# Token numbers ranked and scattered group by group, and a first group that starts its own way, in a decoder layer with routed experts

## The chip, the cores and the metric

The kernel runs on one core of a Trainium2 chip. That core has five engines with instruction queues of their own: TensorE (PE, with its weight loads shown as PEld), VectorE (DVE), ScalarE (ACT), GpSimd (POOL) and SyncE (SP), which here only issues DMAs. The metric is the device time of one call in microseconds (us), the median of three runs.

## The reference

One decoder layer over 32 sequences of 128 tokens with 256 features, in fp32. Cut to what matters here:

```python
x = x + mamba(_layernorm(x))              # in-projection, 4-tap causal convolution, silu, x_dbl, dt,
                                          # scan over 128 steps with 16 states for 512 channels, gate, out-projection
x = x + cross_attention(ctx, _layernorm(x), mask)         # 8 heads; its output bias is b_xo
x = x + ffn(_layernorm(x))

def ffn(x):                               # 4096 tokens, 8 experts
    logits = x @ gate_w
    top_id = argmax(logits)
    xs = x * sigmoid(max(logits))
    act = silu(xs @ rt_gate[e]) * (xs @ rt_up[e])
    routed = (act @ rt_down[e])[top_id]   # each token goes to the one expert of its largest logit
    return swiglu(x, sh_gate, sh_up, sh_down) + routed
```

## The kernel before, in words

The work is cut in 8 groups of 4 sequences (512 tokens). A first part, `phase_a`, does everything but the routed experts. Its heart is a loop of 512 slots, 64 per group: in a slot POOL multiplies one tile of `u`, ACT takes one exponential into `dA`, DVE runs one scan (128x512), PE transposes one result, and DVE adds it to `acc` seven slots later. Around this skeleton five tables (`PE_SLOT`, `ACT_SLOT`, `DVE_SLOT`, `POOL_SLOT`, `SP_SLOT`) say in which slot each other step of a group is issued on each engine. An engine executes its queue strictly in order. A step's `SHIFT` says whether it runs one window ahead of its group's scan (the convolution, `xb`, `cv`, `xc`), in the same window or one behind (attention, shared FFN, routing). So the first group's convolution lies ahead of the first scan with nothing beside it, and the last group's attention and FFN lie behind the last scan.

Ahead of the loop, `setup` loads 13 weights, waits for all of them, scales them, and only then does the loop's code begin, whose first act is to load x of group 0 (`xin`). Its layer norm runs as `m1` and `v1` on ACT (sums and sums of squares), `ln1` on POOL, `n1` on ACT; then `t1` and `xb` on PE (transposes and in-projection, one bank per block of 128 channels). The convolution takes four scaled copies from ACT (`xb`, L673 and L677) and three additions on POOL (`cv`, L892); the silu is two ACT instructions (`th`) and one on POOL (`xc`, L896). When all four blocks `xc2` are ready, PE makes `xd`, ACT copies it, SP sends its B rows to DRAM and back, and `dt` and `dx` follow; then the first scan can run.

Behind the loop, `route_and_run_experts` has two blocks. The first reads the one-hot rows `oh` of all 4096 tokens back from DRAM and works out where each token goes: counts by matmul, a chain of small DVE instructions (`link` waits for each before the next), three large ones (L1085 to L1091) and 32 accumulating matmuls (L1039) that turn positions into the table `slot`, token numbers by tile of 128. There are 39 tiles, each of tokens of one expert. The second block runs over the tiles j. PE: transpose x of tile j+1, gate of j, transpose the activation of j-1, up of j, down of j-1. POOL, in this order: gather x of tile j+3 (an indirect DMA by `slot`, as soon as PE has transposed tile j), wait for `y_read` of j, wait for `added` of j-1, then scatter tile j into `out` with an addition. Rings of three hold x and y.

## Time and profile before

| | us |
|---|---|
| median of 3 runs | 1623.7 (1622.49 to 1624.25) |
| the profiled execution: its time | 1621.81 |
| the profiled execution: its span | 1620.1 |

| engine | busy us | share of the span |
|---|---|---|
| PE | 1315.6 | 81% |
| DVE | 1191.5 | 74% |
| POOL | 1090.8 | 67% |
| ACT | 923.6 | 57% |

The span is the stretch from the first to the last record of the profile; the time of that execution has 1.7 us more around it. Shares of the whole span are means over stages that have different limits: in the page's 40 slices (40.5 us each) DVE stands at 9 tenths in slices 3 to 29 and at 1 to 4 in the last ten, while POOL goes from 8 or 9 to 1 to 4 at the same place. The stages have to be read apart: the start up to the first scan (0 to 72.75), the loop of slots (to about 1197), the last group's attention and FFN (to 1323.8), the routing block (to 1362.7), and the experts (to the end).

### The profile page before, as it was taken

To read this page: it belongs to the slowest core of one execution; us is meant where nothing else is said; L and a number is where in the kernel's file an instruction comes from. 1 tells how busy PE (TensorE), PEld (TensorE's weight loads), DVE (VectorE), ACT (ScalarE), POOL (GpSimd) and SP (SyncE) were. 2 spreads that over 40 slices of the span, in tenths; PEclk is the share of its full clock that TensorE was granted. 3 is DMA by queue.
4 is the path that set the end of the run, shared out by engine and by line. 5 is a ranking of instruction groups with operands and counts; after the bars stand their busy time and mean duration, and the time that the engine had idled before them with its cause. 6 is when DMAs were issued, how large, how long until landed. Compare 5 with 4: busy or idle time off the path is not lost. (4 is left out here: it accounts for less than half of the span.)

```text
span 1620.1 us, 23456 instructions
## 1 busy us (share of the span) xinstructions
PE 1315.6 (81%) x6718; PEld 874.9 (54%) x6718; DVE 1191.5 (74%) x1695; ACT 923.6 (57%) x2151; POOL 1090.8 (67%) x932
## 2 busy tenths in 40 slices
PE   2266696998799789969978997997797566999996
PEld 1143474566467456646745664574564435555554
DVE  0199999999999999999999999999961142222331
ACT  3566569857956885796588569647624400222221
POOL 1699989898888989888797988877631001434342
PEclk9667799999999999999999998998998575999999
DMA  5111210211112121112202110221109000222221
GB/s 155 40 40 40 78 43 31 79 64 34 48 54 73 34 73 53 47 37 69 71 28 80 40 59 21 73 67 33 53 28 323 1 30 13 42 43 42 44 46 26
DMA packets 66347, 91.42 MB, mean 56 GB/s; under 512 B 10256, under 2 KB 37904, under 8 KB 66224
## 3 DMA queue, kind: packets, MB, share of 16 engines
q1 hardware_dynamic: 58736, 79.70, 15.4%
q0 software_dynamic: 7488, 10.23, 3.8%
q8 instruction: 59, 0.97, 0.2%
q14 instruction: 64, 0.52, 0.1%
HBM read 75.75 MB, written 14.16 MB: 55 GB/s over the span
## 5 line engine op out<-in xcount | busy, mean ns | idle before, releaser
L918 POOL TENSOR_TENSOR shared<-shared 128x512 f32<-128x512 f32 x512 | 641.6, 1276 | 60.4 <-DVE shared L820 54.0
L820 DVE TENSOR_TENSOR_SCAN shared<-bank,shared 128x512 f32<-128x512 f32 x512 | 621.1, 1213 | 19.2 <-ACT bank L704 15.2
L704 ACT ACTIVATE bank<-shared,a_neg 128x508 f32<-128x508 f32 x512 | 359.7, 706 | 157.3 <-DVE shared L820 157.0
L566 PE MATMUL bank<-ident,shared 128*128 128x128 f32 x2048 | 326.9, 293 | 101.9 <-DVE acc L827 88.2
L566 PEld LDWEIGHTS bank<-ident,shared 128*128 128x128 f32 x2048 | 257.0, 151 | 238.7 <-DVE shared L820 135.3
L827 DVE SCALAR_TENSOR_TENSOR acc<-bank,c_tok,acc 128x512 f32<-128x512 f32 x480 | 350.1, 729 | 15.5 <-PE bank L566 14.1
L1122 POOL DMA_INDIRECT out<-e_y,slot x39 | 61.9, 1587 | 139.5 <-DVE e_y L1235 136.6
L892 POOL TENSOR_TENSOR shared<-shared 128x508 f32<-128x508 f32 (+2 forms) x96 | 109.6, 1142 | 18.0 <-ACT shared L677 14.2
L625 ACT ACTIVATE sc<-bank,s_nmax 128x128 f32<-128x128 f32 x256 | 92.6, 390 | 36.8 <-DVE s_nmax L772 36.8
L1197 ACT ACTIVATE e_xT<-e_bank 128x256 f32<-128x256 f32 x39 | 15.0, 384 | 164.5 <-PE e_bank L1136 164.5
L1225 DVE SCALAR_TENSOR_TENSOR e_act<-e_th,e_bank 128x512 f32<-128x512 f32 x39 | 26.8, 688 | 106.5 <-ACT e_th L1208 106.5
L415 PE MATMUL bank<-ident,sc 128*128 128x128 f32 x256 | 46.1, 310 | 60.4 <-ACT sc L634 57.1
L634 ACT ACTIVATE sc<-sc,s_rec 128x128 f32<-128x128 f32 x256 | 89.6, 445 | 0.0
L843 POOL TENSOR_SCALAR s_rs<-s_mv 128x4 f32<-128x4 f32 x16 | 3.7, 233 | 121.1 <-DVE s_mv L730 121.1
L410 PE MATMUL bank<-shared,w_in 128*128 128x512 f32 x128 | 76.1, 712 | 8.8 <-ACT sc L625 8.0
L1153 PE MATMUL e_bank<-shared,e_xT 128*128 x156 | 77.6, 621 | 4.4 <-issue 4.2
L410 PE MATMUL bank<-xn1T,w_in 128*128 128x512 f32 x128 | 73.9, 693 | 7.0 <-ACT sc L625 7.0
L1170 PE MATMUL e_bank<-shared,e_actT 128*128 x312 | 73.8, 379 | 0.8 <-ACT e_actT L1214 0.8
L1160 PE MATMUL e_bank<-shared,e_xT 128*128 x156 | 74.2, 598 | 0.0
L1170 PEld LDWEIGHTS e_bank<-shared,e_actT 128*128 128x128 f32 x312 | 59.2, 190 | 25.2 <-issue 19.2
L415 PEld LDWEIGHTS bank<-ident,sc 128*128 128x128 f32 x256 | 32.2, 157 | 70.8 <-issue 66.1
L1001 POOL DMA_INDIRECT e_x<-xs,slot x39 | 38.8, 995 | 46.0 <-DVE slot L1104 31.2
(175 smaller groups left out, 2330.9 us busy)
## 6 DMA issues: line engine op xcount, KB each, us to landing
shared<-b_rows SPq DMA_DIRECT2D x128, 256.0 KB, 3.2
ctx_at<-in_ctxT SPq DMA_DIRECT2D x8, 1024.0 KB, 6.8
shared<-in_x SPq DMA_DIRECT2D x8, 512.0 KB, 3.8
x<-in_x SPq DMA_DIRECT2D x8, 512.0 KB, 4.0
xs<-xn SPq DMA_DIRECT2D x8, 512.0 KB, 3.2
out<-x SPq DMA_DIRECT2D x8, 512.0 KB, 3.0
shared<-in_rt_gate SPq DMA_DIRECT2D x1, 4096.0 KB, 16.3
shared<-in_rt_up SPq DMA_DIRECT2D x1, 4096.0 KB, 26.4
```

What stands on the lines that cost most here:

```text
L410: return nc.tensor.matmul(out, lhsT, rhs, start=first, stop=last)
L415: ins = nc.tensor.transpose(out[:, b * P:(b + 1) * P], src(b), m.ident[:])
L566: ins = nc.tensor.transpose(m.hT[i % HT_BANKS][:, c * P:(c + 1) * P], m.h[:, n % H_RING, c, b * P:(b + 1) * P], m.ident[:])
L625: ins = nc.scalar.activation(m.sc[:, k % ATT_RING, b * P:(b + 1) * P], bank("s", k, g)[:, b * P:(b + 1) * P], ACT.Exp, bias=m.small["nmax" ...
L634: ins = nc.scalar.activation(sc, sc, ACT.Copy, scale=m.small["rec"][:, k * GB + b:k * GB + b + 1])
L704: nc.scalar.activation(m.dA[i % DA_RING].rearrange("p (b t) -> p b t", b=GB)[:, :, 1:P], m.dt[g % 2][:, c, :].rearrange("p (b t) -> p b t" ...
L820: nc.vector.tensor_tensor_scan(m.h[:, n % H_RING, c, :], m.dA[i % DA_RING], m.u[:, i % U_RING, :], 0.0, ALU.mult, ALU.add).then_inc(S["h_r ...
L827: stt(m.acc[:, b, :], m.hT[i % HT_BANKS][:], m.c_tok[g % 2][:, b, n:n + 1], m.acc[:, b, :], ALU.mult, ALU.add).then_inc(S["acc_done"], 1)
L892: tt(cv[:, :, j:P], cv[:, :, j:P], tap[:, :, 0:P - j], ALU.add).then_inc(S["conv_done"], 1)
L918: tt(m.u[:, i % U_RING, :], m.dtx[g % 2][:, c, :], m.bb[:, n % B_RING, :], ALU.mult).then_inc(S["u_ready"], 1)
L1153: ins = nc.tensor.matmul(g_bank[j % 2][:], xT[:, j % 2, k, :], w_gate[:, bass.ds(e * (KD * FF) + k * FF, FF)], start=(k == 0), stop=(k == ...
L1170: ins = nc.tensor.matmul(y_bank[:, 0:D], actT[:, j % 2, k, :], w_down[:, bass.ds(e * (KF * D) + k * D, D)], start=(k == 0), stop=(k == KF ...
```

## The change

One-hot rows are no longer stored. After the routing of a group, a new PE step `rk` adds up, for each token, its rank in its expert's region, and DVE turns it into a place; POOL scatters the token numbers (4 bytes each, 128 per indirect DMA, 4 DMAs per group) to a table `order` in DRAM. `base`, the count of tokens per expert so far, is carried from group to group. The routing block is left with the tile table: which rows of `order` make up tile j. In the expert loop an indirect DMA of its own, `find`, fetches the 128 token numbers of a tile, five tiles ahead. The wait for `added` now stands at the top of POOL's turn.

The first group gets a start of its own: x is loaded first, before the weights; mean and variance come from DVE (`bn_stats`); the taps are three multiply-adds of DVE straight from PSUM; the silu is one ACT and one DVE instruction; `xd` starts on each block of channels when it is there; dt of blocks 2 and 3 is moved behind the first `dA`. The bias `b_xo` is added by a one-row matmul in `xo` and no longer by POOL (`bx`). The slot tables have new numbers nearly throughout; one pair of lines of one table stands in the diff.

```diff
@@ end of DVE_SLOT
-             ("lg", 0): 70, ("dn", 0): 70, ("dn", 1): 76}
...
+             ("lg", 0): 70, ("dn", 0): 71, ("dn", 1): 71, ("rk", 0): 77}
@@ ahead of program()
+ACT_FIRST = {("dt.0", 2): 0, ("dt", 2): 0, ("dt.0", 3): 1, ("dt", 3): 1}
@@ setup
-            load(m.w_in[:], a["w_in"].rearrange("(k p) n -> p k n", p=P))
...
-            sp.wait_ge(sems["w"], load.n)
-            sp.sem_inc(sems["w_loaded"], 1)
+            sp.dma_start(m.xin[:], a["x"][0:GT].rearrange("(b p) c -> p b c", p=P)).then_inc(S["x_in"], 16)
+            sp.dma_start(m.w_in[:], a["w_in"].rearrange("(k p) n -> p k n", p=P)).then_inc(S["w_in"], 16)
@@ PE
                     for kk in range(KD):
-                        ins = mm(o, m.q_up[:, kk, b * P:(b + 1) * P], m.w_xo[:, KD + kk, :], False, kk == KD - 1)
+                        mm(o, m.q_up[:, kk, b * P:(b + 1) * P], m.w_xo[:, KD + kk, :], False, False)
+                    ins = mm(o, m.plus_one[32:33, :].broadcast_to([1, P]), m.b_xo, False, True)
+                elif name == "rk":
+                    pe.wait_ge(S["onehot"], g + 1)
+                    wait_read(pe, "rk", 0, g - 1)
...
+                    mm(blocks, row, m.region[0:1, :, :], True, False)
+                    mm(blocks, m.before[:], m.oh[:, GB:2 * GB + 1, :], False, False)
+                    for b in range(1, GB + 1):
+                        mm(blocks, m.plus_one.broadcast_to([P, P]), m.oh[:, GB - b:2 * GB + 1 - b, :], False, False)
+                    ins = mm(blocks, row, m.base[0:1, :].unsqueeze(1).broadcast_to([1, GB + 1, E]), False, True)
@@ DVE
+            def first_stats():
+                dve.wait_ge(S["x_in"], 16)
+                for b in range(GB):
+                    nc.vector.bn_stats(st[:, 6 * b:6 * b + 6], m.xin[:, b, :]).then_inc(S["first_bn"], 1)
...
+            def first_conv(k):
+                dve.wait_ge(S["tap"], 3 * (k + 1))
...
+                for j in range(1, 4):
...
+                    ins = stt(cv[:, :, j:P], xb[:, :, 0:P - j], m.conv_w[:, k, 3 - j:4 - j], cv[:, :, j:P], ALU.mult, ALU.add)
+                elif name == "rk":
+                    wait_full(dve, "rk", 0, g)
+                    wait_count(dve, "scattered", 16 * GB * g)
+                    nc.vector.tensor_tensor(at, blocks[:, 0:GB, :], m.oh[:, GB:2 * GB, :], ALU.mult
+                                            ).then_inc(S["place"], 1)
+                    nc.vector.tensor_copy(m.base[:], blocks[:, GB, :]).then_inc(bank_free("rk", 0, g), 1)
+                    nc.vector.tensor_reduce(m.small["place"][:], at, AX.X, ALU.add).then_inc(S["place"], 1)
+                    nc.vector.tensor_copy(m.place[:], m.small["place"][:]).then_inc(S["place_ready"], 1)
@@ POOL
-                elif name == "bx":
-                    pool.wait_ge(S["ln2_ready"], GB * (g + 1))
-                    tt(m.x1[:], m.x1[:], m.b_xo[:].unsqueeze(1).broadcast_to([P, GB, D]), ALU.add).then_inc(S["bias_added"], 1)
+                elif name == "sc":
...
+                    nc.gpsimd.indirect_dma_start(a["order"], bass.IndirectOffsetOnAxis(ap=m.place[:, part:part + 1], axis=0),
+                                                 m.token[:, part:part + 1], None).then_inc(S["scattered"], 16)
@@ SP, end of phase_a
+            sp.wait_ge(S["scattered"], 16 * GB * GROUPS)
@@ route_and_run_experts, first block, POOL
-                pool.wait_ge(s_slots, 2)
+                pool.wait_ge(s_rows, 1)
+                for j in range(T_RING):
+                    find(j)
                 for j in range(X_RING):
-                    gather(slot, j, j, s_first)
+                    gather(pool, j, s_first)
@@ second block, POOL
                 for j in range(TILES):
-                    place = j % X_RING
+                    if j >= 1:
+                        pool.wait_ge(S[f"added{(j - 1) % Y_RING}"], 16 * ((j - 1) // Y_RING + 1))
+                    if j + T_RING < TILES:
+                        find(j + T_RING)
                     if j + X_RING < TILES:
                         pool.wait_ge(S["xT_full"], j + 1)
-                        gather(slot, j + X_RING, place, S[f"x{place}"])
+                        gather(pool, j + X_RING, S[f"x{j % X_RING}"])
                     pool.wait_ge(S["y_read"], j + 1)
-                    if j >= 1:
-                        pool.wait_ge(S[f"added{(j - 1) % Y_RING}"], 16 * ((j - 1) // Y_RING + 1))
```

What this makes of POOL's queue in the expert loop, from its second block's first instruction on. In these rows `e_x<-xs` is the gather, `e_token<-order` the find, `out<-e_y` the scatter with addition; `c_added`, `c_xT_full`, `c_y_read` are the semaphores `added`, `xT_full`, `y_read`. Before:

```order
L1001 DMA e_x<-xs,slot 128x256 [waits c_xT_full]
L1122 DMA out<-e_y,slot 4224x256 [waits c_y_read]
L1001 DMA e_x<-xs,slot 128x256 [waits c_xT_full]
L1122 DMA out<-e_y,slot 4224x256 [waits c_added0,c_y_read]
L1001 DMA e_x<-xs,slot 128x256 [waits c_xT_full]
L1122 DMA out<-e_y,slot 4224x256 [waits c_added1,c_y_read]
```

and in the changed kernel, at the same place:

```order
L1111 DMA e_token<-order,row 128x1
L1118 DMA e_x<-xs,e_token 128x256 [waits t_token3,c_xT_full]
L1190 DMA out<-e_y,e_token 4224x256 [waits c_y_read]
L1111 DMA e_token<-order,row 128x1 [waits c_added0]
L1118 DMA e_x<-xs,e_token 128x256 [waits t_token4,c_xT_full]
L1190 DMA out<-e_y,e_token 4224x256 [waits c_y_read]
```

The wait for the scatter of the tile before has moved from the scatter to the find, and with it ahead of the gather; each turn has three indirect DMAs in place of two.

The end of POOL's queue in `phase_a`, behind the last layer norm (`ln3`) of group 7. Before:

```order
L850 TENSOR_SCALAR s_nb<-s_nb 128x4 [waits s_rs3]
L901 TENSOR_SCALAR s_score<-s_top 128x4 [waits s_top_tanh]
L905 TENSOR_TENSOR xn<-xn,s_score 128x1024 [waits s_bank_full,s_ln3_ready,s_score]
L347 UNCONDITIONAL_BRANCH
L1011 UNCONDITIONAL_BRANCH [waits barrier_Pool_Activation_PE_DVE_SP_gather]
```

and now:

```order
L1022 DMA order<-token,place 34688x1 x2
L1010 TENSOR_SCALAR s_score<-s_top 128x4 [waits s_top_tanh]
L1014 TENSOR_TENSOR xn<-xn,s_score 128x1024 [waits s_bank_full,s_ln3_ready,s_score]
L1019 IOTA token 128x4 [waits s_scattered]
L1022 DMA order<-token,place 34688x1 [waits s_place_ready,s_tokens]
L1022 DMA order<-token,place 34688x1 x3
L353 UNCONDITIONAL_BRANCH
```

Four scatters of group 7 stand behind its last product, and wait for its place (`s_place_ready`).

## Rows read from the trace of the kernel before

**Rows 1.** Window: length, busy PE, PEld, DVE, ACT, POOL, granted clock, DMA share, GB/s.

```profile
1300.00:1620.00 320.00, 272.75 (x1000) 169.32 (x998) 94.56 (x173) 59.42 (x121) 104.00 (x86) 0.91 0.21 36
```

**Rows 2.** Timeline of the start: start us, us, instruction, count, idle and its releaser.

```profile
0.81 0.43 SPq L246 DMA_DIRECT2D w_in<-in_w_in  x1
...
13.04 0.38 SPq L353 DMA_DIRECT2D shared<-in_x  x1
...
17.28 0.42 ACT L641 ACTIVATE shared<-shared 128x256 f32<-128x256 f32 x1 [5.06 <-DMA shared<-in_x]
...
21.51 0.20 POOL L877 TENSOR_SCALAR s_rs<-s_ssq 128x4 f32<-128x4 f32 x1 [2.20 <-ACT shared L646]
...
28.04 9.08 PE L410 MATMUL bank<-shared,w_in 128*128 128x512 f32 x16 [0.78 <-ACT shared L575]
...
31.83 0.78 ACT L673 ACTIVATE shared<-bank,conv_b,conv_w 128x512 f32<-128x512 f32 x1 [3.94 <-PE bank L410]
...
58.26 5.89 PE L410 MATMUL bank<-shared 128*128 128x512 f32 x8 [21.15 <-POOL shared L896]
...
72.75 1.23 DVE L820 TENSOR_TENSOR_SCAN shared<-bank,shared 128x512 f32<-128x512 f32 x1 [4.40 <-ACT bank L704]
```

**Rows 3.** DVE's groups in the loop, 72 to 1197: count, busy us, mean ns, idle before.

```profile
L820 DVE TENSOR_TENSOR_SCAN shared<-bank,shared 128x512 f32<-128x512 f32 x512 | 621.1, 1213 | 19.2 <-ACT bank L704 15.2 <-POOL shared L918 1.7 <-issue 1.5
L827 DVE SCALAR_TENSOR_TENSOR acc<-bank,c_tok,acc 128x512 f32<-128x512 f32 x479 | 349.4, 729 | 14.8 <-PE bank L566 13.3
...
L727 DVE BATCH_NORM_STATS2 s_st<-x 128x6 f32<-128x256 f32 x56 | 19.6, 413 | 0.7
L756 DVE TENSOR_TENSOR x<-x,bank 128x512 f32<-128x512 f32 x28 | 19.2, 685 | 12.1 <-PE bank L410 5.9 <-DMA x<-in_x 5.6
...
L792 DVE TENSOR_REDUCE s_m<-s_eq 128x4 f32<-128x32 f32 x6 | 1.1, 186 | 0.2
```

**Rows 4.** POOL's costliest group in the same stretch.

```profile
L918 POOL TENSOR_TENSOR shared<-shared 128x512 f32<-128x512 f32 x511 | 640.4, 1276 | 60.4 <-DVE shared L820 54.0 <-DMA shared<-b_rows 5.7
```

**Rows 5.** Timeline from the end of `phase_a` through the routing block.

```profile
1310.66 1.85 PE L410 MATMUL bank<-gate_w,xnT 128*128 128x8 f32 x16
...
1319.56 0.69 DVE L754 SCALAR_TENSOR_TENSOR x<-bank,x 128x512 f32<-128x512 f32 x1 [2.76 <-PE bank L410]
...
1323.84 0.36 SPq L1008 DMA_DIRECT2D oh_all<-onehot  x1
...
1341.81 0.48 DVE L1097 TENSOR_REDUCE owner_f<-past 128x39 f32<-128x312 f32 x1
...
1359.23 0.95 POOL L1001 DMA_INDIRECT e_x<-xs,slot  x1 [0.30 <-issue]
...
1362.75 0.66 PE L1136 MATMUL e_bank<-e_ident,e_x 128*128 128x128 f32 x2 [7.37 <-PEq L1005]
```

**Rows 6.** Timeline of POOL in the expert loop.

```profile
1377.67 1.64 POOL L1122 DMA_INDIRECT out<-e_y,slot  x1 [13.04 <-DVE e_y L1235]
...
1383.49 1.59 POOL L1122 DMA_INDIRECT out<-e_y,slot  x1 [2.88 <-DVE e_y L1235]
1385.38 1.00 POOL L1001 DMA_INDIRECT e_x<-xs,slot  x1 [0.30 <-issue]
...
1395.65 1.58 POOL L1122 DMA_INDIRECT out<-e_y,slot  x1 [2.95 <-DVE e_y L1235]
...
1609.81 1.55 POOL L1122 DMA_INDIRECT out<-e_y,slot  x1 [2.93 <-DMA out<-e_y,slot]
```

**Rows 7.** The chain that ended last, its end: start us, us, what.

```profile
1605.33 3.73 DMA out<-e_y,slot
...
1609.10 0.71 issue
```

**Rows 8.** Windows of PE alone: length, busy us, granted clock, DMA share, GB/s.

```profile
400.00:410.00 10.00, 4.50 (x30) 0.97 0.08 28
...
1260.00:1265.00 5.00, 0.04 (x3) 0.50 0.00 2
```

More of the change, by code:

```diff
@@ L132, in program @@
             if 0 <= group < GROUPS:
-                steps.setdefault(window * SLOTS + slot, []).append((name, k, group))
+                at = first.get((name, k), window * SLOTS + slot) if group == 0 else window * SLOTS + slot
+                steps.setdefault(at, []).append((name, k, group))
     return steps
@@ L510, in step @@
                         wait_read(pe, "t1", kk, g)
+                    if g == 0:
+                        pe.wait_ge(S["w_in"], 16)
                     kk = int(second)
@@ L636, in step @@
                         ins.then_inc(S["normed"], 1)
+                elif name in ("m1", "v1") and g == 0:
+                    return
                 elif name == "m1":
@@ L853, in step @@
                 name, _, part = name.partition(".")
-                part = int(part) if part else 2
+                part = int(part) if part else 3 if name == "sc" else 2
+                if g == 0 and name in ("nm1", "cv", "xc"):
+                    return
                 if name == "yz":
```

341 lines of the change are left out of this document (182 added, 159 removed), and 88 rows, old and new, of tables (ACT_SLOT, DVE_SLOT, PE_SLOT, POOL_SLOT).

## Prediction, made before the changed kernel ran

> **What bounds the kernel now.** I read the page first, then the windows by stage, the timelines where one stage hands over to the next, the groups of DVE in the loop, and last the queue of POOL in the expert stage. The kernel is five stretches in a row, and each has its own limit. (1) The start, 0 to 72.75, is one chain with nothing beside it: x is issued only at 13.04, the in-projection begins at 28.04, `xd` at 58.26, the first scan at 72.75 [rows 2]. (2) The loop, 72.75 to about 1197, is bound by DVE: 621.1 us of scans and 349.4 of additions to `acc` alone, and the idle time ahead of them small: 19.2 and 14.8 [rows 3]. POOL there waits 60.4 us for DVE and others ahead of `u` [rows 4], so it has some room. (3) The last group, to 1323.84, and (4) routing, from 1323.84 to PE's first transpose at 1362.75, are chains again [rows 5]. (5) The experts: the window from 1300 to 1620 shows PE busy for 272.75 of 320 us [rows 1], which looks like a PE bound. It is not quite one, and the forecast hangs on this.
>
> **The expert stage's cycle.** Call S(k) the start of the scatter of tile k and G(k) that of its gather. G(k+2) stands on POOL right behind S(k-2), and it starts 1385.38 - 1383.49 = 1.89 us after it. The tile gathered there is transposed by PE at the head of the turn in which tile k is finished, so S(k) can't come before G(k+2) has landed and PE has worked through one turn: 1395.65 - 1385.38 = 10.27 us [rows 6]. I followed both distances through the stage: the first is 1.88 to 1.94 in all 35 pairs, the second 10.1 to 10.4 in 30 of 35 (in the others a stall of PE stretches it). Their sum, 12.16 for two tiles, is a closed loop, 6.1 us a tile, and (1609.81 - 1377.67) / 38 = 6.11 [rows 6]. So what POOL does between a scatter and the next gather is on the path, half of it per tile.
>
> **The change, part by part.** Each term against the profiled execution (span 1620.1, time 1621.8).
>
> *Experts.* In the new order the gather stands behind the wait for `added` of the tile before and behind the find. The scatter with addition takes 3.73 us from its start to its landing, and another 0.71 until POOL starts what waited for it, with a few hundredths for the queue: 4.48 from S to the next start [rows 7]. The find is not in the trace. The nearest row is the gather, an indirect DMA of 128 rows too: 0.95 to 1.00 and 0.30 of issue ahead of what follows [rows 5, 6]; the scatter's 1.58 is the upper end, and 0.5 (half a gather, since the descriptors are as many but the rows short) the lower. I take 1.0. Then S to G is 4.48 + 1.0 + 0.3 = 5.78 in place of 1.89, the loop is 5.78 + 10.25 = 16.03 for two tiles, 8.0 a tile. POOL's own turn (4.48 + 1.3 + 1.3 = 7.1) is shorter and doesn't bind; neither does PE's work. The last tiles have no find, and the last three no gather: S(34) = S(0) + 17 x 16.03 = 272.5, S(36) is 14.7 later, and the last two follow by 5.6 and 4.5: 297.3, against 232.1 before. **+65**. Bounds: with a find of 0.5 and a return of 9.8 7.65 a tile, +51; with a find of 1.6 and a return of 10.8, 8.6 a tile, +85.
>
> *Start.* x goes out first, at about 0.8 as `w_in` does now, and needs 17.28 - 13.04 = 4.2: there at 5.0. DVE's statistics are four of 0.41 and six small ones of 0.19 [rows 3], with their waits 2.6; from there `ln1`, `n1`, `t1` take the 28.04 - 21.51 = 6.5 that they take now. The in-projection begins at about 14.3 instead of 28.04: 13.7. The weights, issued next, take under 12.3 us (0.81 to 13.04, where they are all there [rows 2]), and the first tap needs them at 18: hidden. From the in-projection to `xd` it is 30.2 now [rows 2]. New: 3.8 to the first tap, and then by the order of ACT's queue (each silu's tanh stands ahead of the next tap) tap 0.8, three multiply-adds of 0.73 [rows 3] and waits 2.3, tanh 0.7, tap 0.8, 2.3, silu 0.7, tanh 0.7, tap 0.7, 2.3, 0.7, 2.3, and silu, tanh, silu 2.1: 20.2, a gain of 10. From `xd` to the first scan it is 14.5 now; three of its four blocks no longer wait for the last (of its 5.9 us some 2 stay), and with two of four `dt` moved the broadcast rows and `dx` come last instead, 1.2 earlier: a gain of 5.1. **-29**; bounds -24 (x slowed by `w_in` beside it, ACT and DVE handing over with more delay) to -31.
>
> *Loop.* DVE gets four small instructions per group, six groups of them inside the loop: 0.9 us each group by the 0.19 of its like [rows 3], 5.3. PE gets seven tiny products (16 such take 1.85 [rows 5], so 14 records 1.6) and one-row products in `xo` (1.8), which can show as more waiting for PE. POOL gets four scatters of about 1.3 per group and loses `bx`; its 60.4 us of waiting [rows 4] cover that. Against it, the 5.6 us that DVE waits for x of the residual [rows 3] should go, because `dn` and with it the store and the load are five slots earlier. **+2**, bounds -8 (the new tables remove some of the other waits) to +14 (the cover is not where the scatters stand).
>
> *Last group.* `rk` of group 6 ahead of the out-projection 1.6 and the bias products 1.3. At the end, DVE's last addition at 1319.56 + 0.69 [rows 5] is followed today by a store and the next block at 1323.84. New: `rk` on PE 1.6, four DVE instructions 0.9, four scatters 1.3 apart, landing 3.3 after the last one starts (between 2.6 for a gather and 3.73), and 0.7: the block begins 6.6 later. **+9.5**, bounds +7 to +13.
>
> *Routing.* From 1323.84 to 1362.75 it is 38.9 [rows 5]. New: fourteen DVE instructions, six of them like the reduction of 0.48 [rows 5] and eight of 0.2, with links and constants 5.9; five finds 6.3 and two gathers 2.5 ahead of the last gather's start, and 1362.75 - 1359.23 = 3.5 from there to PE, with some issue time: 18.5. **-20.4**, bounds -18 to -22.
>
> Sum: -29 + 2 + 9.5 - 20.4 + 65 = +27, so 1649 against the profiled 1621.8. The median of the runs is 1.9 above that execution; I say **1650**.
>
> A rule on the price of such a DMA: the Trainium skill (DMA: Bandwidth & Descriptors, Anatomy of one DMA) puts one issued from GpSimd at about 2.0 us and bytes over 436 GB/s, which for the 128 KB of a tile is an estimate of 2.3. Here the accumulating scatter takes 3.73 [rows 7], and the row decides; by the page the cycle would be 1.4 shorter per two tiles, the term 27 us less, and the sum about 1622.
>
> **Rivals.**
>
> A. *The expert loop takes no harm* (6.1 a tile, as before): the find and the moved wait fit into POOL's idle time, of which there are 2.88 and 2.95 us a turn ahead of the scatters [rows 6]. Then all other terms stand alone: 1621.8 - 38 = 1584, and with the median 1586. It decides at one point: 38 us over 38 intervals, so up to 7.1 a tile the change gains, above it loses. For it speaks that idle time; against it that the idle time lies behind the gather, while the added work lies ahead of it. Chance 0.06.
>
> B. *The cycle closes, but shorter* (find 0.5, landing sooner because POOL issues nothing meanwhile), 7.2 a tile: 1649 - 30 = 1619, 1621 with the median. Against it: the 3.73 was measured with nothing behind it. Chance 0.11, in good part within 0.2% of the kernel before.
>
> C. *PE's clock falls in the expert stage*. PE would be busy for 5.8 of 8 us. In a window of the loop with 4.50 of 10 us busy the granted clock is 0.97, and with PE nearly idle (0.04 of 5) it is 0.50 [rows 8], 1.2 GHz. If the stage ran at 0.85 in the mean, the return of 10.25 would be 1 us longer, 0.5 a tile: +19, 1669. The Trainium skill (TensorE: Matmul & The Clock Gate, What's actually happening) has the low level follow on idleness and the high one on sustained work; with this cycle it could go either way. Chance 0.15.
>
> D. *POOL's scatters hold up the loop*: if they found no cover, 28 times 1.3 less seven `bx`, +20: 1669. POOL runs up to three tiles of `u` ahead of DVE, which speaks against it. Chance 0.08.
>
> My forecast has 0.60. What a measurement of this kernel can tell from no change is about 0.2%, 3 us. Slower by more: forecast, C, D and a small part of B, 0.85. Within: from B, 0.05. Faster: A and the rest of B, 0.10. The range reaches from the lower bounds of experts and loop together, 1628, to C or D, 1670; the forecast's own is 1635 to 1665.
>
> **What would show it.** First scan at about 44 (start right); `xd` at 34. Scans ending about 1155 after a loop as long as before within 10 us. First gather's block about 7 us later relative to the last `dn`, PE's first transpose about 18.5 us after the routing block begins. In the experts: the idle time ahead of the scatter gone or small, a find starting 4.5 us after each scatter and released by the DMA `out`, 16.0 us from S(k-2) to S(k), PE waiting for `e_x` by some 2 us a tile at a clock near 1. The prediction is wrong if S(k) - S(k-2) is under 14.2, or if the find takes much less than a gather, or if the loop is off by more than 12 us either way.

## The result, and the profile after

The changed kernel takes 1693.3 us (median of 4 runs, 1690.8 to 1695.0) against 1623.1 us of the kernel before on the same chip: a ratio of 1.044, 95% interval 1.041 to 1.047. The forecast was 1650 and its range ended at 1670. The direction was right; the size was short by 43 us. The profiled execution has a span of 1691.6, 71.5 more than before; PE is busy for 81% of it as before, DVE for 71% instead of 74%.

Cut at the same places as in the prediction, the two traces give this (us, changed minus before):

| stretch | forecast | measured |
|---|---|---|
| start, to the first scan | -29 | -29.1 (43.61 for 72.75) |
| loop, first scan to the last group's attention | +2 | +20.0 |
| last group, to the last addition of `dn` | +2.9 | +4.8 |
| from there to the routing block | +6.6 | +12.7 (16.96 for 4.28) |
| routing, to PE's first transpose | -20.4 | -20.4 (18.5) |
| first transpose to S(0) | 0 | -0.6 |
| experts, S(0) to S(38) | +65 | +84.4 (316.6 for 232.1) |
| S(38) to the end | 0 | -0.2 |

Two terms carry the miss, the loop and the experts, and the end of the first block a smaller one.

The start, from the timeline of the changed kernel (start us, us, instruction, count, idle before and its releaser), to be held against [rows 2]:

```profile
0.82 0.44 SPq L260 DMA_DIRECT2D shared<-in_x  x1
...
4.87 1.41 DVE L784 BATCH_NORM_STATS2 s_st<-shared 128x6 f32<-128x256 f32 x4 [1.90 <-DMA shared<-in_x]
...
13.91 9.48 PE L418 MATMUL bank<-shared,w_in 128*128 128x512 f32 x16 [1.18 <-ACT shared L598]
...
17.82 0.78 ACT L605 ACTIVATE shared<-bank,conv_b,conv_w 128x512 f32<-128x512 f32 x1 [3.96 <-PE bank L418]
...
32.90 3.37 PE L418 MATMUL bank<-shared 128*128 128x512 f32 x4 [0.89 <-DVE shared L820]
...
43.61 1.22 DVE L929 TENSOR_TENSOR_SCAN shared<-bank,shared 128x512 f32<-128x512 f32 x1 [3.96 <-POOL shared L1035]
```

x is there at 4.9, the in-projection starts at 13.9 (forecast 14.3), the last `xd` products at 32.9, the scans at 43.6 (forecast 44). The sum came where it was put, its inner links less exactly: from the in-projection to those products it is 19.0 us where 20.2 were put, and from there to the first scan 10.7 where 9.4 were put (the products take 3.37, not "some 2"). These two misses cancel.

The end of the first block and the routing, timeline of the changed kernel, against [rows 5]:

```profile
1315.13 0.69 DVE L844 SCALAR_TENSOR_TENSOR x<-bank,x 128x512 f32<-128x512 f32 x1 [2.76 <-PE bank L418]
...
1318.42 1.02 POOL L1022 DMA_INDIRECT order<-token,place  x1 [7.53 <-DVE place L898]
...
1322.29 0.97 POOL L1022 DMA_INDIRECT order<-token,place  x1 [0.30 <-issue]
...
1332.15 0.09 DVE L1151 MEMSET e_ones<- 128x32 f32 x1 [14.49 <-PEq L353]
...
1337.92 1.02 POOL L1111 DMA_INDIRECT e_token<-order,row  x1 [4.99 <-DVE row L1169]
...
1350.64 0.66 PE L1204 MATMUL e_bank<-e_ident,e_x 128*128 128x128 f32 x2 [33.63 <-PEq L1122]
```

The four scatters start 1.3 us apart, as put; but the routing block begins 9.9 us after the last of them starts, not 4. The last one lands 8.2 us after its start (3.3 were put), and from there to the next block it is 1.7 (0.7 were put).

POOL in the expert stage of the changed kernel (timeline), against [rows 6]:

```profile
1423.03 1.61 POOL L1190 DMA_INDIRECT out<-e_y,e_token  x1 [0.30 <-issue]
1427.10 0.97 POOL L1111 DMA_INDIRECT e_token<-order,row  x1 [2.45 <-DMA out<-e_y,e_token]
1428.37 0.96 POOL L1118 DMA_INDIRECT e_x<-xs,e_token  x1 [0.30 <-issue]
1433.50 1.60 POOL L1190 DMA_INDIRECT out<-e_y,e_token  x1 [4.17 <-DVE e_y L1303]
...
1440.18 1.61 POOL L1190 DMA_INDIRECT out<-e_y,e_token  x1 [0.30 <-issue]
```

The find starts 4.07 after the scatter, released by its landing, and the gather 5.34 after it (forecast 5.78): the first half of the round is a little shorter than put. The second half, gather to the scatter two tiles before it, is 1440.18 - 1428.37 = 11.8, where 10.25 was taken from before. Over the stage the means are 5.4 and 11.7, the round 17.1 for two tiles. PE in the same stretch shows where the 1.45 us are:

```profile
1424.61 0.44 PE L1204 MATMUL e_bank<-e_ident,e_x 128*128 128x128 f32 x2 [3.17 <-DMA e_x<-xs,e_token]
1425.46 3.42 PE L1221 MATMUL e_bank<-shared,e_xT 128*128 x4 [0.41 <-ACT e_xT L1265]
1428.71 0.60 PE L1212 MATMUL e_bank<-e_ident,e_act 128*128 128x128 f32 x4
1429.15 1.88 PE L1228 MATMUL e_bank<-shared,e_xT 128*128 x4
```

After 3.17 us of idling for `e_x`, the gate's four records take 3.42 us; `up`, the same work 3.7 us later, takes 1.88. The granted clock while the gate's records run (PE alone: length, busy us and records, granted clock, DMA share, GB/s):

```profile
1425.46:1428.70 3.24, 3.24 (x4) 0.55 0.24 34
```

That is rival C's mechanism: nearly all of that stretch is at the low level of 1.2 GHz (0.50).

### The profile page after: what moved, and what is told of

It reads as the page before. It is cut to its first block and busy times, and to the rows that moved or that the text cites. A ratio compares the mean times of both kernels' runs of the same rounds, so it can differ in the third digit from the quotient of the medians.

```text
span 1691.6 us, 23771 instructions
## 1 busy us (share of the span) xinstructions
PE 1377.6 (81%) x6826; PEld 897.4 (53%) x6826; DVE 1202.2 (71%) x1737; ACT 914.7 (54%) x2120; POOL 1127.7 (67%) x988
## 5 line engine op out<-in xcount | busy, mean ns | idle before, releaser
L751 ACT ACTIVATE bank<-shared,a_neg 128x508 f32<-128x508 f32 x512 | 356.1, 698 | 143.2 <-DVE shared L929 142.2
L589 PE MATMUL bank<-ident,shared 128*128 128x128 f32 x2048 | 340.6, 299 | 87.4 <-DVE acc L936 75.3
L589 PEld LDWEIGHTS bank<-ident,shared 128*128 128x128 f32 x2048 | 262.2, 154 | 261.5 <-DVE shared L929 145.2
L1190 POOL DMA_INDIRECT out<-e_y,e_token x39 | 62.6, 1605 | 103.9 <-DVE e_y L1303 96.1
L1221 PE MATMUL e_bank<-shared,e_xT 128*128 x156 | 102.6, 796 | 7.5 <-ACT e_xT L1265 5.8
L1111 POOL DMA_INDIRECT e_token<-order,row x39 | 38.1, 976 | 91.8 <-DMA out<-e_y,e_token 82.1
L1001 POOL TENSOR_TENSOR shared<-shared 128x508 f32<-128x508 f32 (+2 forms) x84 | 95.8, 1140 | 5.0
L1204 PE MATMUL e_bank<-e_ident,e_x 128*128 128x128 f32 x78 | 16.7, 298 | 88.6 <-DMA e_x<-xs,e_token 54.5
L418 PE MATMUL bank<-xn1T,w_in 128*128 128x512 f32 x128 | 71.5, 655 | 11.8 <-ACT sc L662 11.7
L418 PE MATMUL bank<-shared,w_in 128*128 128x512 f32 x128 | 72.3, 668 | 10.4 <-ACT sc L662 9.2
L1276 ACT ACTIVATE e_th<-e_bank 128x512 f32<-128x512 f32 x39 | 23.3, 597 | 95.4 <-PE e_bank L1221 95.4
L1228 PE MATMUL e_bank<-shared,e_xT 128*128 x156 | 74.0, 597 | 0.0
```

The lines of the kernel that those rows point to most:

```text
L418: return nc.tensor.matmul(out, lhsT, rhs, start=first, stop=last)
L589: ins = nc.tensor.transpose(m.hT[i % HT_BANKS][:, c * P:(c + 1) * P], m.h[:, n % H_RING, c, b * P:(b + 1) * P], m.ident[:])
L751: nc.scalar.activation(m.dA[i % DA_RING].rearrange("p (b t) -> p b t", b=GB)[:, :, 1:P], m.dt[g % 2][:, c, :].rearrange("p (b t) -> p b t" ...
L1001: tt(cv[:, :, j:P], cv[:, :, j:P], tap[:, :, 0:P - j], ALU.add).then_inc(S["conv_done"], 1)
L1190: nc.gpsimd.indirect_dma_start(a["out"], bass.IndirectOffsetOnAxis(ap=token[:, j:j + 1], axis=0), y[:, j % Y_RING, :], None, compute_op=AL ...
L1221: ins = nc.tensor.matmul(g_bank[j % 2][:], xT[:, j % 2, k, :], w_gate[:, bass.ds(e * (KD * FF) + k * FF, FF)], start=(k == 0), stop=(k == ...
```

## The experiments

All were timed beside the kernel before (stores_behind ran once). wait_last, find_ahead, ring4, gather_first and busy_in_wait are edits of the changed kernel, before_wait_first and before_bias_product of the kernel before; all others are built on gather_first. "Group" is the mean distance of the first scans of groups 2 to 7 (five distances), read from the scans' starts; before 143.5, changed 147.0. "Round" is S(k-2) to S(k), in two halves: from S(k-2) to the gather G(k+2), and the return from G(k+2) to S(k).

| kernel | median us | ratio to before (95%) | group | round | experts S(0) to S(38) |
|---|---|---|---|---|---|
| changed | 1693.3 | 1.044 (1.041-1.047) | 147.0 | 17.1 | 316.6 |
| wait_last | 1631.3 | 1.007 (1.005-1.010) | 146.5 | 13.45 | 251.2 |
| find_ahead | 1657.0 | 1.021 (1.019-1.024) | 146.4 | 15.05 | 281.9 |
| ring4 | 1624.8 | 1.002 (1.001-1.004) | 146.4 | 13.3 | 245.4 |
| before_wait_first | 1671.2 | 1.031 (1.028-1.034) | 143.5 | 15.05 | 281.8 |
| gather_first | 1609.1 | 0.993 (0.991-0.995) | 146.5 | 12.4 | 232.1 |
| busy_in_wait | 1668.3 | 1.029 (1.025-1.033) | 146.9 | 15.65 | 290.8 |
| no_bias_product | 1582.6 | 0.976 (0.973-0.980) | 143.7 | 12.2 | 229.9 |
| old_tables | 1632.0 | 1.007 (1.004-1.009) | 149.4 | 12.5 | 235.4 |
| bias_half | 1591.5 | 0.983 (0.979-0.986) | 144.8 | 12.2 | 229.8 |
| bias_pool | 1584.9 | 0.979 (0.974-0.983) | 143.9 | 12.2 | 229.7 |
| no_ranking | 1582.0 | 0.975 (0.971-0.978) | 144.4 | 12.4 | 232.5 |
| combined | 1592.2 | 0.981 (0.978-0.984) | 144.8 | 12.25 | 230.4 |
| before_bias_product | 1650.3 | 1.019 (1.016-1.021) | 147.2 | 12.4 | 233.5 |
| stores_behind | 1613.5 | one run | 146.5 | 12.4 | 232.5 |

### The expert stage: what sets the round

POOL's turn in the changed kernel is wait for `added`, find, gather, wait for `y_read`, scatter. **wait_last**:

```diff
-                    if j >= 1:
-                        pool.wait_ge(S[f"added{(j - 1) % Y_RING}"], 16 * ((j - 1) // Y_RING + 1))
                     if j + T_RING < TILES:
                         find(j + T_RING)
...
                     pool.wait_ge(S["y_read"], j + 1)
+                    if j >= 1:
+                        pool.wait_ge(S[f"added{(j - 1) % Y_RING}"], 16 * ((j - 1) // Y_RING + 1))
```

> The changed kernel with the wait for `added` of the tile before moved from the head of POOL's turn back to directly ahead of the scatter; find, gather and everything else stay. Theory L (latency loop: S(k-2) to G(k+2), then G(k+2) to S(k), two tiles a round): the first distance falls from 5.3 to 1.6 + 0.3 + 1.3 = 3.2 us, the return to the 10.3 of before or a little above, so 13.5 to 13.8 us per two tiles instead of 17.06, S(0) to S(38) about 255 to 265 us instead of 316.6, the run about 1630 to 1640 (rival 'find is what costs': if the find and not the wait made the round long, it would stay over 16 us per two tiles and the run over 1675). Theory P (POOL's own turn, wait + find + gather + scatter, sets the pace): nothing is taken from the sum of the turn, so no gain beyond 5 us.

Measured: the round 13.45 (forecast 13.5 to 13.8), halves of 3.20 and 10.25, 62 us faster than the changed kernel. The wait's place was most of the loss.

**find_ahead** puts the find ahead of the wait and leaves the gather behind it:

```diff
-                    if j >= 1:
-                        pool.wait_ge(S[f"added{(j - 1) % Y_RING}"], 16 * ((j - 1) // Y_RING + 1))
                     if j + T_RING < TILES:
                         find(j + T_RING)
+                    if j >= 1:
+                        pool.wait_ge(S[f"added{(j - 1) % Y_RING}"], 16 * ((j - 1) // Y_RING + 1))
```

> The changed kernel with the find moved ahead of the wait for `added`, the gather still behind the wait. Theory L: the find's 1.28 us are hidden in the wait, S(k-2) to G(k+2) falls from 5.3 to 4.1, the round from 17.06 to 15.8, the stage by 18 x 1.28 = 23 us, the run about 1670. If the return is stretched by PE's clock, a shorter wait may give back some tenths more (1665). Theory P: the same 1.28 is gone from the turn, but at 1.28 a tile, 48 us: 1645. Theory C (PE's clock alone makes the stage slow): nothing, 1690.

Measured: halves of 4.10 and 11.0 in the mean, the stage 281.9, the run 1657. The find's 1.28 went as put; another 0.7 went from the mean return (11.7 to 11.0), and the granted clock of the stage rose from 0.90 to 0.95. That mean hides two values. PE waits 1.6 to 1.95 us for `e_x` in every round; in 10 of 17 rounds the return is 10.2 to 10.45 all the same, and in 7 it is 11.7 to 12.05. In the changed kernel the wait is 3.0 to 3.3 us and the return 11.55 to 11.9 in every round but the last. So the shorter wait does not make the low clock milder, it makes it rarer. The run is 13 us below what the loop alone gave, and 8 us below the lower number with the clock in it.

**ring4**:

```diff
-X_RING = Y_RING = 3
+X_RING, Y_RING = 4, 3
```

> The changed kernel with four buffers for the gathered tiles instead of three, order of POOL's turn unchanged. Theory L: the round now spans three tiles (5.3 + 10.3 = 15.6, 5.2 a tile) and no longer binds; POOL's turn of 4.1 + 1.28 + 1.28 = 6.66 a tile (the short of the two spacings now) takes over: S(0) to S(38) about 253 us, one more gather ahead (+1.3), the run about 1629. Theory C: with PE's waits spread and short the clock is back near 1, which belongs to the same outcome; if instead the stage stays over 290 us, the loop is not what binds. Theory 'gather bandwidth or landing': no change, 1690.

Measured: 1624.8 (forecast 1629), the scatters 6.5 to 7.1 apart up to the last tiles. POOL in ring4 (timeline) has no idle time left but the wait for the landing:

```profile
1420.26 1.60 POOL L1190 DMA_INDIRECT out<-e_y,e_token  x1 [0.30 <-issue]
1424.41 0.98 POOL L1111 DMA_INDIRECT e_token<-order,row  x1 [2.55 <-DMA out<-e_y,e_token]
1425.70 0.96 POOL L1118 DMA_INDIRECT e_x<-xs,e_token  x1 [0.30 <-issue]
1426.96 1.61 POOL L1190 DMA_INDIRECT out<-e_y,e_token  x1 [0.31 <-issue]
```

With a fourth buffer the round spans three tiles and no longer binds; POOL's own turn of 6.70 does. In the changed kernel that turn is only every second spacing (6.68, then 10.4): both limits are there, and the round is the longer.

**before_wait_first** makes the opposite edit in the kernel before:

```diff
+                    if j >= 1:
+                        pool.wait_ge(S[f"added{(j - 1) % Y_RING}"], 16 * ((j - 1) // Y_RING + 1))
                     if j + X_RING < TILES:
                         pool.wait_ge(S["xT_full"], j + 1)
                         gather(slot, j + X_RING, place, S[f"x{place}"])
                     pool.wait_ge(S["y_read"], j + 1)
-                    if j >= 1:
-                        pool.wait_ge(S[f"added{(j - 1) % Y_RING}"], 16 * ((j - 1) // Y_RING + 1))
```

> The kernel before with one edit: the wait for `added` moved from directly ahead of the scatter to the head of POOL's turn, ahead of the gather. No find, old routing and old start. Theory L: S(k-2) to G(k+2) from 1.89 to 4.1, the return 10.3 to 11.5 (by what PE's clock does), 14.4 to 15.6 a round instead of 12.2; the stage 275 to 297 us instead of 232, the run 1665 to 1687. If the wait alone is harmless and the finds do it, the run stays at 1623.

Measured: 1671.2, the stage 281.8, halves of 4.09 and 10.95. This is the same stage as find_ahead's to 0.1 us in a kernel without any find: the moved wait alone costs the kernel before 50 us.

**gather_first** is wait_last with the gather ahead of the find:

```diff
-                    if j + T_RING < TILES:
-                        find(j + T_RING)
                     if j + X_RING < TILES:
                         pool.wait_ge(S["xT_full"], j + 1)
                         gather(pool, j + X_RING, S[f"x{j % X_RING}"])
+                    if j + T_RING < TILES:
+                        find(j + T_RING)
```

> The changed kernel with POOL's turn in the order gather, find, wait for `y_read`, wait for `added`, scatter (the order of the kernel before, with the find behind the gather). Theory L (latency loop): S(k-2) to G(k+2) is 1.9 again, the return 10.3, 12.2 a round; the finds lie in POOL's idle time. S(0) to S(38) 232 to 235 us instead of 316.6, PE's granted clock 1.0 in the stage, the run 1607 to 1612, faster than the kernel before. Rival (a find costs its 1.28 on the path wherever it stands): round 13.4, the run 1631.

Measured: 1609.1, the stage 232.1 as before. POOL in gather_first (timeline):

```profile
1424.71 1.62 POOL L1190 DMA_INDIRECT out<-e_y,e_token  x1 [2.77 <-DVE e_y L1303]
1426.63 0.98 POOL L1118 DMA_INDIRECT e_x<-xs,e_token  x1 [0.30 <-issue]
1427.92 0.96 POOL L1111 DMA_INDIRECT e_token<-order,row  x1 [0.30 <-issue]
1430.53 1.61 POOL L1190 DMA_INDIRECT out<-e_y,e_token  x1 [1.65 <-DVE e_y L1303]
```

The gather stands 1.92 behind the scatter, and the find lies in what was idle time (2.77 and 1.65 of it are left). Three swapped instructions turn 4.4% slower into 0.7% faster.

### The clock in the expert stage

**busy_in_wait** leaves POOL as it is in the changed kernel and keeps PE busy ahead of its wait:

```diff
                 def transpose_x(j):
+                    if j >= X_RING and j % 2 == 1:
+                        for k in range(DUMMIES):
+                            nc.tensor.matmul(xT_bank[:, D:2 * D], ident[:], w_gate[:, 0:D], start=True, stop=True)
                     if j >= X_RING:
                         pe.wait_ge(S[f"x{j % X_RING}"], 16 * (j // X_RING))
...
+DUMMIES = 6
```

> The changed kernel, POOL untouched. PE gets six products of 256 columns (idle work into an unused half of a bank, 6 x 0.43 = 2.6 us at full clock, about twice that at the low one) ahead of its wait for `e_x` in every second turn, where it idles 3.1 us. Theory C (the return is 11.7 instead of 10.3 because the clock falls during that idle time): the gate products behind the wait take 1.9 us instead of 3.4, the return 10.3 to 10.6, the round 15.6 to 15.9, the stage 20 to 27 us shorter, the run 1664 to 1672, granted clock in the stage over 0.95. Rival (the return is longer for another reason, the find and gather being issued beside it): the products only fill the wait, clock up, return still 11.7, the run 1693 or above.

PE in busy_in_wait (timeline), the idle work first:

```profile
1427.69 2.75 PE L1201 MATMUL e_bank<-shared,e_ident 128*128 128x256 f32 x12
1430.29 0.38 PE L1207 MATMUL e_bank<-e_ident,e_x 128*128 128x128 f32 x2
1430.96 1.98 PE L1224 MATMUL e_bank<-shared,e_xT 128*128 x4 [0.29 <-issue]
```

The gate behind it takes 1.98 where it took 3.42, the return is 10.3 where it was 11.7 in the mean, the stage 25.8 us shorter, the run 25. Windows of PE from 1400 to 1500 (length, busy us and records, granted clock, DMA share, GB/s), first the kernel before, then the changed kernel, then busy_in_wait, then gather_first:

```profile
1400.00:1500.00 100.00, 95.52 (x353) 1.00 0.26 43
```

```profile
1400.00:1500.00 100.00, 79.02 (x256) 0.90 0.22 32
```

```profile
1400.00:1500.00 100.00, 95.16 (x358) 1.00 0.23 34
```

```profile
1400.00:1500.00 100.00, 95.66 (x353) 1.00 0.29 43
```

The clock's share of the changed kernel's loss is 26 us, by an edit that leaves POOL's queue as it is. In the Trainium skill (TensorE: Matmul & The Clock Gate, What's actually happening) the throttled level is the default and activity releases it. The trace agrees: behind one idle time of 3.2 us in 17 the next four records take 3.42 us in place of 1.88, and with useless products in its place they take 1.98.

### The loop: which of the added work counts

**no_bias_product**:

```diff
                     for kk in range(KD):
-                        mm(o, m.q_up[:, kk, b * P:(b + 1) * P], m.w_xo[:, KD + kk, :], False, False)
-                    ins = mm(o, m.plus_one[32:33, :].broadcast_to([1, P]), m.b_xo, False, True)
+                        ins = mm(o, m.q_up[:, kk, b * P:(b + 1) * P], m.w_xo[:, KD + kk, :], False, kk == KD - 1)
```

> The order of gather_first, and the one-row product that adds the bias in `xo` left out (the bias is missing from the result). It is 2.8 us of PE per group in the trace. Theory Q (the loop's 3.5 us a group come from PE's added work, 2.8 of bias and 2.3 of ranking, because PE is nearly as full as DVE): the group's length falls from 146.9 to 144.5 to 145.5, loop and tail together 10 to 17 us shorter than gather_first. Rival T (the rewritten slot tables do it): under 4 us.

Measured: 26.5 us less than gather_first, more than forecast: in the two traces the loop and the last group are 21 us shorter, where 10 to 17 were put. The group falls by 2.75, what the product takes of PE. Groups from 72 to 1150 (count, busy us, mean ns, idle before), gather_first:

```profile
L846 DVE TENSOR_TENSOR x<-x,bank 128x512 f32<-128x512 f32 x26 | 17.7, 681 | 14.3 <-PE bank L418 14.3
L418 PE MATMUL bank<-w_dt,constants 1*128 1x256 f32 x50 | 17.3, 426 | 0.0
```

and no_bias_product:

```profile
L845 DVE TENSOR_TENSOR x<-x,bank 128x512 f32<-128x512 f32 x28 | 19.1, 681 | 1.8 <-PE bank L418 1.0
```

The product stands at the end of `xo`, and DVE stands behind `xo` with its addition: 14.3 us of waiting, of which 1.8 stay.

**before_bias_product** puts the same product into the kernel before and takes `bx` off POOL there (of a table only the entry is shown, here and below).

```diff
+                        mm(o, m.q_up[:, kk, b * P:(b + 1) * P], m.w_xo[:, KD + kk, :], False, False)
+                    ins = mm(o, m.plus_one[0:1, :].broadcast_to([1, P]), m.b_xo[0:1, :], False, True)
...
-("bx", 0): 33,
```

> The kernel before with one edit: the bias of `xo` added by the one-row product on PE (as in the changed kernel) instead of by `bx` on POOL; tables otherwise as they were, no ranking in the groups. If the product costs the loop what it costs in the changed kernel (2.75 us a group, 26.5 us in all), the group goes from 143.5 to 146 to 147 and the run to 1640 to 1648. Rival (it costs only beside the ranking, when PE has more to do): under 1630.

Measured: +30.5 us, group 147.2, a little above what was put (1640 to 1648, 146 to 147). The bias alone, moved from POOL to PE, makes a group of the kernel before as long as one of the changed kernel; on these tables it costs 3.7 us a group, not 2.75. The groups of instructions from 72 to 1170, against the `x<-x,bank` row of [rows 3]:

```profile
L757 DVE TENSOR_TENSOR x<-x,bank 128x512 f32<-128x512 f32 x26 | 17.8, 683 | 28.7 <-PE bank L410 19.7 <-DMA x<-in_x 9.0
```

**bias_half** replaces the 32-bit row by two 16-bit rows in one product (rows 0 and 32 of 64, the others zero); **bias_pool** puts the addition back on POOL.

```diff
-                    ins = mm(o, m.plus_one[32:33, :].broadcast_to([1, P]), m.b_xo, False, True)
+                    ins = mm(o, m.ones_two[0:64, 0:1].broadcast_to([64, P]), m.b_two[0:64, :], False, True)
```

and bias_pool, on no_bias_product:

```diff
+("bx", 0): 33,
...
+                elif name == "bx":
+                    pool.wait_ge(S["ln2_ready"], GB * (g + 1))
+                    tt(m.x1[:], m.x1[:], m.w_xo[:, 0, :].unsqueeze(1).broadcast_to([P, GB, D]), ALU.add).then_inc(S["bias_added"], 1)
```

> The order of gather_first, and the bias of `xo` added by one product of two 16-bit rows (the bias rounded to 16 bits, and what the rounding left) in place of the product of one 32-bit row: the product stays where it was, only shorter (one record in place of two, about 0.25 us in place of 0.7). If the length of the product is what no_bias_product gained by, about 2/3 of its 26.5 us come back: the group 144.3 to 145, the run 1588 to 1594. Rival: any product at that place costs a fixed handover or a wait, and less than 8 us are gained (over 1601).

> The order of gather_first without the bias product, and the addition `bx` on POOL where the kernel before had it (step 33, between `xc` 0 and `xc` 1), with columns of another weight in the bias's place, since the bias has no room there (the sum is another one, of the same size). 2.4 us of POOL per group beside the four scatters. Theory Q (POOL has room, PE has not): the group 143.7 to 144.3 as in no_bias_product, the run 1583 to 1589. Rival (POOL with scatters and bias together is full): the group above 145.5, the run above 1597.

Measured: bias_half 1591.5, 17.6 of the 26.5 us (the record is 280 ns, one in place of two of 426); bias_pool 1584.9, within 2.3 us of no_bias_product, beside four scatters a group. POOL has the room, and PE has not. With 1.1 us of the product's 2.8 left in a group, 8.9 of the 26.5 us are left: the loss follows the product's length.

**old_tables** has the slot tables of the kernel before (the tables on the minus side of the change's diff), with

```diff
-("bx", 0): 33,
-("oh", 0): 2,
+("rk", 0): 70
+("rk", 0): 77
+("sc.0", 0): 116, ("sc.1", 0): 124, ("sc.2", 0): 131, ("sc", 0): 137
```

> The order of gather_first, and the five slot tables of the kernel before, with only the new steps (`rk`, `sc`) at their new places and `bx` and `oh` gone. Theory Q (added work on PE and DVE, not the tables): the group stays at 146 to 147.5 us, the run within 8 us of gather_first, start a few us later. Theory T (the tables): the group falls to about 144.5 (143.5 and the 1.1 us of new DVE instructions), the run 10 to 15 us below gather_first.

Measured: the group 149.4 and the run 23 us slower than gather_first. Neither theory had that. The rewritten tables don't cost, they give 2.9 us a group back. On the old tables the added work costs 5.9 us a group (149.4 - 143.5).

**no_ranking** takes `rk` out of the tables of PE and DVE and the scatters out of POOL's.

```diff
-("rk", 0): 70
-("rk", 0): 77
-("sc.0", 0): 116, ("sc.1", 0): 124, ("sc.2", 0): 131, ("sc", 0): 137
...
-            nc.vector.memset(m.base[:], 0.0)
+            nc.vector.memset(m.base[:], float(GT))
```

> The order of gather_first with the bias product kept and the ranking left out: no products of `rk`, no DVE instructions behind them, no scatters; every expert is given 512 rows of the empty token (the experts work on those). It takes 2.3 us of PE, 1.35 us of DVE and 4 us of POOL out of a group. Theory Q (DVE pays its own instructions in full, and PE's at about one to one): the group falls by 2.5 to 3.6, from 146.5 to 143 to 144, the loop and tail 20 to 30 us shorter. Theory D' (only DVE's own instructions count): by 1.35, to 145.1. Behind the last `dn` the four products, four instructions and four scatters go as well: from there to the routing block 4 to 5 us instead of 17, so the run about 1568 to 1580 by Q. Rival D (the scatters on POOL are what stalls the loop): DVE's waits for `u` vanish, 7 us in the loop, and PE's stay.

Measured: the group 144.4, 2.05 less than with it, between the two theories (1.35 and 2.5). The ranking costs its own DVE instructions and a part of its PE time. Loop and last group together are 14 us shorter (20 to 30 were put), from the last addition to the routing block 5.7 are left (4 to 5 were put), and the run of 1582.0 is just outside the 1568 to 1580 of the better theory. Rival D had nothing to take away: from 72 to 1150 no wait of DVE's scans is put down to POOL, neither in gather_first nor here.

### The end of the first block

**stores_behind** holds the last group's two stores until the scatters have landed:

```diff
                     sp.wait_ge(S["xs_ready"], g + 1)
+                    if g == GROUPS - 1:
+                        sp.wait_ge(S["scattered"], 16 * GB * GROUPS)
```

and the same ahead of the store of `out`.

> The order of gather_first, with the last group's two stores of 512 KB held back until its four scatters have landed. Rival W (the stores, issued 2.5 us ahead, slow the scatters down): the four land 3.3 to 4 us after they start and the last is there 4.8 us after the first landed at most (1.28 apart). Theory V (scatters of four-byte rows are worked off one behind the other, 1.9 to 3 us each): the landings stay 4.8, 6.5, 7.6, 8.2 us after their starts within a few tenths, 2 to 3 us apart.

The landings of the last four scatters (the line on the tile `order`, its last row), first the changed kernel, then stores_behind:

```profile
DMA to landing us min/median/max: 4.8/7.0/8.2
```

```profile
DMA to landing us min/median/max: 5.8/8.5/10.1
```

Without the stores the landings come no sooner: the four are there at 1322.2, 1325.7, 1328.1, 1330.4, 2.3 to 3.5 us apart, though issued 1.3 apart. Rival W (the stores slow them down) falls. Theory V's numbers missed as well: the landings come 1.0 to 1.9 us later than in the changed kernel, where "within a few tenths" was put. In the loop of the changed kernel, where scatters stand 13 us or more apart, they land in 2.3 to 5.3.

The DMA packets of stores_behind tell where the time is not. First from 1316 to 1322.7, then from 1322.7 to 1330.5:

```profile
DMA packets 128, 0.00 MB, mean 0 GB/s; under 512 B 128, under 2 KB 128, under 8 KB 128
```

```profile
DMA packets 0, 0.00 MB, mean 0 GB/s; under 512 B 0, under 2 KB 0, under 8 KB 0
```

These 128 packets are all that the four scatters have, and the last starts at 1322.0. They follow the issues at the same 1.3 us; what comes late is the landing, up to 8.4 us behind the last packet, with no other transfer on the core. What passes in that time the trace does not show.

**combined** is bias_half, the conversion of the places folded into the sum, and the wait for `scattered` moved from the end of the first block to just ahead of the first find.

```diff
-            sp.wait_ge(S["scattered"], 16 * GB * GROUPS)
...
+                pool.wait_ge(scattered, 16 * GB * GROUPS)
                 pool.wait_ge(s_rows, 1)
```

> bias_half, with two more edits: the places are written as whole numbers by the summing instruction itself (the conversion of 0.8 us in every group goes), and the wait for the last scatters stands in the routing block directly ahead of the first find instead of at the end of the block before, so that DVE's 5.9 us of routing arithmetic lie beside their landing. Against bias_half: 0.8 x 8 = 6 us in the loop and tail, 6 us between the last `dn` and the first find: the run 1574 to 1582. Rival (the landings of the last four scatters are slow because the stores of 1 MB issued ahead of them hold the queues): nothing changes between the last `dn` and the first find, 1583 to 1588.

Measured: 1592.2, as bias_half, where 1574 to 1582 were put; neither edit gave anything. The timeline of combined:

```profile
1300.34 0.69 DVE L850 SCALAR_TENSOR_TENSOR x<-bank,x 128x512 f32<-128x512 f32 x1 [2.76 <-PE bank L420]
...
1307.30 0.97 POOL L1027 DMA_INDIRECT order<-token,place  x1 [0.30 <-issue]
...
1318.22 0.09 DVE L1158 MEMSET e_ones<- 128x32 f32 x1 [15.54 <-PEq L356]
```

No wait for the scatters is written in the first block any more, and still the next block begins 17.9 us after the last addition, 1.7 after the last landing (1316.54). What ends the block on POOL is a record of its queue (times in ns, then its start in us):

```profile
L356 POOLq DRAIN  x1: 13332/13332/13332, 1304.6 to 1304.6; - x1
```

It ends at 1317.9, 1.35 us behind the last landing; in the changed kernel and in stores_behind the same record ends 1.36 and 1.35 behind it. So the wait on SP held back nothing that POOL's end of the block did not hold back anyway. That the routing arithmetic could lie beside the landings if it stood in the first block was not tried. The conversion of 0.78 us in each group went out of DVE's busy time, but the group stayed at 144.8: DVE waits more for PE instead.

The best of the kernels that compute the whole layer is bias_half, 1591.5 against 1619.7 of the kernel before in the same call, ratio 0.983; combined can't be told from it.

## Why the prediction was right, and where it was wrong

The direction was right and the forecast of the size was wrong: the mechanism of the expert loop held, but three terms of the sum were put too low.

**Start and routing: right**, to 0.1 us each, by durations and links read off the trace before. For the routing the inner links hold too (first find 5.8 us in, where 5.9 were put). In the start the 0.1 is partly luck: two links missed by 1.2 and 1.3 us in opposite directions.

**Experts: the step "the return of 10.25" failed.** The loop of latencies was the right mechanism: it also gave wait_last, ring4 and gather_first to within a few us, and the falsifier (a round under 14.2) did not strike. The first half was put at 5.78 and is 5.4, since the find starts 4.07 after the scatter and not 4.48. The return was carried over from a stage in which PE hardly waited (busy for 95.52 of 100 us at a granted clock of 1.00), and it measured 11.7. The forecast itself made PE wait "some 2 us a tile", named what that does to the clock, and then kept it out of the sum as rival C at 0.15. C was not a rival but a consequence. Its price was 19 us; busy_in_wait measured 26. (The lower bound of this term was also added up wrongly: 4.48 + 0.5 + 0.3 + 9.8 is 15.08, so 7.54 a tile and +48, not 7.65 and +51. It decided nothing.)

**Loop: the step "can show as more waiting for PE" was given no price**, and it was the term. The prediction called itself wrong if the loop was off by more than 12 us; it was off by 18. The bias product was put at 1.8 us of PE a group, it is 2.8 (426 ns for a record of one row, where one of 128 rows takes 383), and the ranking at 1.6, it is 2.3. Of the bias's time nearly all was paid, and of the ranking's some; the rewritten tables gave 2.9 us a group back, which leaves 3.0 in gather_first and 3.5 in the changed kernel. By the Trainium skill (TensorE: Matmul & The Clock Gate, Why this matters for your kernels) a single product of 32 rows takes the time of one of 128. The trace agrees in that few rows save nothing: the record of one row takes 426 ns beside 383. The place does the rest: `xo` ends right ahead of an addition for which DVE stands waiting. The edit moved 2.4 us from POOL, which had 60 us of idle time [rows 4], to PE, which had little (134 to 144 us busy in each 160 from 220 on); I had looked at POOL for what came and not at PE. Rival D (POOL's scatters stall the loop, +20) had nearly the loop's number, by luck and for the wrong reason: bias_pool puts both on POOL and loses nothing.

**Last group and block end: the step "landing 3.3 after the last one starts" failed**: 8.2. The four scatters were priced as gathers are, and their landings come 2 to 3.5 us apart where they are issued 1.3 apart; why is open. The handover behind the landing was put at 0.7 and is 1.7. The rest of the 16.96 (products, DVE, four issues) is as put.

The misses add up: 19 + 18 + 8 = 45 us, all to one side, 43 with the rest.

**Chances.** C and the loop's price came true together, while the range was made of single cases: its upper end of 1670 held C or D, never both. The upper bounds of the five parts, as the prediction gives them (-24, +14, +13, -18, +85), add up to +70 and 1694 with the median's 1.9, where the measurement lies. Two small slips besides: 1650 less the two lower bounds named (14 and 10) is 1626 and not 1628, and four times 0.41 with six times 0.19 is 2.8 and not 2.6.

## What to carry over

When a latency moves into a closed round, write down both halves of the round and ask what the longer wait does to the engine that waits: its clock is part of the sum, not a rival. Before work moves from one engine to another, look at the receiver's busy share and at who stands right behind the place; a product at the end of a chain for which DVE waits was paid nearly in full here, at both lengths tried. A wait that guards a scatter belongs directly ahead of the scatter, behind every load that the next tiles need.

## What the runs showed of the hardware that was not expected

- Scatters of 128 rows of 4 bytes to DRAM, issued 1.3 us apart, land 1.9 to 3.5 us apart (4.8 to 8.2 us after their starts, 5.8 to 10.1 in stores_behind), though their packets follow the issues; finds, reads of the same 4 bytes from the same buffer, issued as closely, land in 2.63 to 2.70 each. The Trainium skill (DMA: Bandwidth & Descriptors, Specifications) has transfers under 512 B done as read-modify-write. That would fit writes being the slow ones, but no run here tells this cause from another.
- The first block did not end on POOL before its indirect DMAs had landed: its `DRAIN` ended 1.35 us behind the last landing and the next block began 1.7 behind it, with no wait written for it.
- An idle time of 3.0 to 3.3 us of PE in each 17 us costs 1.45 us of slower records behind it, 26 us over the stage. One of 1.6 to 1.95 us in each 15 costs about as much in 7 of 17 rounds and nothing in the other 10.
- DVE's conversion of 4 numbers per row takes 0.6 to 0.8 us in the groups of the changed kernel and 0.17 in the last one, where POOL stands still. Whether POOL's work beside it is the cause was not tested.
